# Loading x first: layer-norm constants and columns issued by ScalarE, positions second to last

**Trace summary.** One profiled execution on the slowest core, in us unless ns is written; L12 is line 12 of the kernel. 1 busy time (PEld: TensorE's weight loads), 2 busy tenths in 40 slices (PEclk: granted clock), 3 DMA queues, 4 the chain that ended last, 5 costly groups with the idle time before them and its releaser, 6 DMA issues.

```text
span 391.7 us, 6133 instructions; the slowest of 8 cores (381.3 to 391.7 us)
## 1 busy us (share of the span) xinstructions
PE 350.9 (90%) x2453; PEld 203.4 (52%) x2464; DVE 231.3 (59%) x583; ACT 154.9 (40%) x264; POOL 51.0 (13%) x86
## 2 busy tenths in 40 slices
PE   6899858987799799899997898999999999998996
PEld 4676757536586345532332264344654322386874
DVE  2526693299643564887677536774267766128663
ACT  3231460436122324446565642421443657520222
POOL 4001089200000000612122200000030000000000
PEclk9898995899559979999998999999999999999999
DMA  7999930000000000000000011000000000000000
GB/s 161 329 312 273 318 112 0 1 2 0 5 0 2 1 0 2 1 0 3 0 2 0 3 42 68 0 0 0 0 2 0 2 0 1 3 0 2 2 0 27
DMA packets 8048, 16.37 MB, mean 42 GB/s; under 512 B 3186, under 2 KB 5715, under 8 KB 7380
## 3 DMA queue, kind: packets, MB, share of 16 engines
q1 hardware_dynamic: 8020, 15.99, 13.8%
HBM read 15.72 MB, written 0.26 MB: 41 GB/s over the span
## 4 chain that ended last, share of the span: by engine, by line
PE 61%; DVE 27%; ACT 7%; issue 4%; DMA 1%; SPq 0%; DVEq 0%
PE banks L1255 8%; PE banks L332 8%; PE banks L1197 5%; PE banks L1279 4%; PE banks L1236 3%; PE banks L348 3%; DVE banks L1406 3%; PE banks L352 2%; PE banks L1491 2%; PE banks L1492 2%; ACT rstd L365 2%; DVE bias_parts L2110 2%; DVE sq L375 2%; PE banks L538 1%; PE banks L672 1%
## 5 line engine op out<-in xcount | busy, mean ns | idle before, releaser
L332 PE MATMUL banks<-zerosb_wide,zerosb 128*128 128x256 bf16 x669 | 91.2, 286 | 1.3 <-POOL zerosb_wide L2185 1.3
L332 PEld LDWEIGHTS banks<-zerosb_wide,zerosb 128*128 128x128 bf16 x669 | 67.6, 104 | 23.7 <-issue 9.1
L1255 PE MATMUL banks<-wide 128*64 128x512 f32 (+3 forms) x192 | 41.1, 518 | 0.6 <-ACT rstd L1300 0.5
L1316 ACT ACTIVATE wide<-banks 128x1024 f32<-128x1024 f32 (+3 forms) x48 | 38.2, 809 | 8.6 <-PE banks L1236 8.3
L1406 DVE CUSTOM_DVE_ANT_0 banks<-banks,const 128x128 f32<-128x128 f32 (+3 forms) x64 | 30.7, 511 | 10.9 <-PE banks L1279 10.3
L1197 PE MATMUL banks<-tiles,f 128*128 128x512 bf16 x89 | 24.3, 385 | 4.4 <-DVE tiles L1152 1.3
L1279 PE MATMUL banks<-tiles 128*128 128x512 bf16 (+4 forms) x95 | 24.3, 334 | 3.8 <-DVE small L1406 3.0
L1409 DVE TENSOR_REDUCE small<-banks 128x1 f32<-128x512 f32 x32 | 20.5, 686 | 6.4 <-PE banks L1279 6.2
L362 ACT ACTIVATE sq<-banks 128x256 f32<-128x256 f32 x18 | 6.9, 385 | 40.5 <-PE banks L348 40.2
L375 DVE TENSOR_TENSOR sq<-banks,rstd 128x256 f32<-128x256 f32 x18 | 6.8, 420 | 26.1 <-ACT rstd L368 26.1
L1279 PEld LDWEIGHTS banks<-tiles 64*128 64x128 bf16 (+1 forms) x96 | 7.4, 94 | 25.8 <-DVE small L1406 12.2
(11 more groups left out here) (445 smaller groups left out, 595.3 us busy)
## 6 DMA issues: line engine op xcount, KB each, us to landing
f<-in_L_ffn_f SPq DMA_DIRECT2D x1, 2048.0 KB, 14.9
f<-in_f_down SPq DMA_DIRECT2D x1, 2048.0 KB, 21.6
turned<-in_f_turned SPq DMA_DIRECT2D x1, 1728.0 KB, 17.0
wide<-in_stack_const SPq DMA_DIRECT2D x1, 1536.0 KB, 8.1
wide<-in_wmod SPq DMA_DIRECT2D x1, 1152.0 KB, 9.2
wide<-in_mask SPq DMA_DIRECT2D x1, 1024.0 KB, 5.2
wide<-in_spread SPq DMA_DIRECT2D x1, 512.0 KB, 19.2
wide<-in_L_attn_Wv SPq DMA_DIRECT2D x1, 512.0 KB
```

The source lines that it names most:

```text
L332: nc.tensor.matmul(ps[place["bank"]][:, 0:256], zerosb[:], zerosb_wide[:], start=True, stop=True)
L1255: i = nc.tensor.matmul(ps[PV_BANK][64 * half:64 * half + 64, o:T], values[:, c:c + 64], exps[:, ring(v).start + half, o:T], start=v % (ste ...
L1316: nc.scalar.activation(exps[:, ring(t), o:T], banks[:, t_banks(t), o:T], ACT.Exp).then_inc(sem("att_exp"), 1)
```

**Old kernel.**

| what | before |
|---|---|
| time of the slowest core, median of 2 runs | 392.87 us (391.4 to 394.33) |
| the profiled execution: its time, its span | 393.46 us, 391.7 us |
| spans of the 8 cores | 381.3 to 391.7 us |
| PE, DVE, ACT, POOL busy | 90%, 59%, 40%, 13% |
| GB/s moved, first six slices of 9.8 us | 161, 329, 312, 273, 318, 112 |
| KB of the groups behind one another on the queue: wide (Wv, bv row, earlier), f2 weights, qk3 | 512 + 4 + 448, 1728, 128 |
| KB of x, of the positions | 256, 2 |

**Reference program.**

```python
mod = (_silu(L0_c) @ L0_wmod).reshape(L0_c.shape[0], 6, 1, -1)
...
h = _layernorm(x, axis=-1) * (1 + ca) + sa
x = x + ga * _L0_attn_ref(h, L0_attn_Wq, ...)
h = _layernorm(x, axis=-1) * (1 + cb) + sb
x = x + gb * _L0_ffn_ref(h, L0_ffn_controller, L0_ffn_f1, L0_ffn_f2, L0_ffn_bias)
...
# the last layer's block
def rope(t, pos):
    inv = 1.0 / ROPE_BASE ** (jnp.arange(0, hd, 2, dtype=jnp.float32) / hd)
    f = pos[:, None, :, None].astype(jnp.float32) * inv
    emb = jnp.concatenate([f, f], axis=-1)
    cos, sin = (jnp.cos(emb), jnp.sin(emb))
```

**Patch.** Three groups leave their places in SyncE's list. x becomes the first copy; the layer-norm constants, the columns and the bias row are issued by ScalarE, ahead of its table load; the positions move behind the third layer's query and key weights, ahead of the last group only.

```diff
         loads = {
-            "pos_in": [(pos_i, d["positions"])],
-            "ln_consts_in": [const_part("center", "freq")],
             "x_in": [(X[:], d["x"])],
-            "columns_in": [(columns[:], d["columns"]), (bias_row[:, 0:384], d["bias_row"])],
             "wmod0_in": [(wmod[:, 0], d["wmod"][:, 0])],
             "a0_in": [(wkv0[:], d["kv0"]), (wq0[:], d["L0_attn_Wq"]), const_part("same16", "group8")],
...
             "wide_in": [(wv3_wide, d["L3_attn_Wv"]), (bv3_row, d["bv3_row"]), (raw_earlier, d["earlier"])],
             "f2_in_w": [(turned[:], d["f2_turned"])],
             "a3_in": [(wqk3[:], d["qk3"])],
+            "pos_in": [(pos_i, d["positions"])],
             "f3_in": [...],
         }
+        loads_act = {
+            "ln_consts_in": [const_part("center", "freq")],
+            "columns_in": [(columns[:], d["columns"]), (bias_row[:, 0:384], d["bias_row"])],
+        }
...
         @block.scalar
         def _(act):
+            for group, copies in loads_act.items():
+                for dst, src in copies:
+                    act.dma_start(dst, src).then_inc(sem(group), 16)
             log_exp_tables()
             loaded(act, "columns_in")
```

More of the change, by code:

```diff
@@ L2067, in build @@
             "a3_in": [(wqk3[:], d["qk3"])],
+            "pos_in": [(pos_i, d["positions"])],
             "f3_in": [(wqkv4[:], d["qkv4"]), (wo4[:], d["L3_ffn_wo"]), (w14[:], d["L3_ffn_w1"]), (w24[:], d["L3_ffn_w2"].rearrange("(f p) d -> p f d", p=128))],
         }
+        loads_act = {
+            "ln_consts_in": [const_part("center", "freq")],
+            "columns_in": [(columns[:], d["columns"]), (bias_row[:, 0:384], d["bias_row"])],
+        }
         def loaded(engine, group):
-            engine.wait_ge(sem(group), 16 * len(loads[group]))
+            engine.wait_ge(sem(group), 16 * len((loads if group in loads else loads_act)[group]))
         def prep():
```

**After the run.** Run time went up by 2.1%.

The changed kernel takes 401.15 us (median of 11 runs, 397.67 to 404.7) against 391.93 us for the kernel before (10 runs, 390.62 to 394.99). The ratio is 1.0212, 95% interval 1.0167 to 1.0257; it leaves out runs in a slower state of the chip, which the two medians do not (without them the changed kernel's median is 400.69 us). The change made the kernel slower by about 8 us.

A forecast was written before the change was run, and what follows sets the result against it. Bound by x at the head and the positions' angles: 55.2 + 8.4 gives 63.6, plus about 1 and 1.97, the copy near 66.2, 6.4 us late; 392.9 + 6.4 gives 399.3. Predicted 399.0 us, range 393.5 to 402.5.

The forecast's parts named there:

- When they land: Positions behind the wide group and 1,856 KB more: they land near 51.5 us, while VectorE stands from about 44.7.
- 45.97 and 5.8: Landing of the positions: the wide group's last copy releases GpSimd at 45.97; 1,856 KB at 318 GB/s take 5.8 us more.
- GpSimd's memset holds the angles: Rotary angles on VectorE: GpSimd's memset, 0.9 us earlier, runs from 49.9 to 55.2 and holds them until 55.2.
- About 1 us for GpSimd's casts behind the memset: Between angles and turned matmuls: GpSimd's casts that follow the memset add about 1 us to 63.6.
- 1.97 us for the turned matmuls: Turned matmuls on TensorE, behind the angles: they take 1.97 us, so the copy of 59.76 starts near 66.2.
- A gain of 0.9 us at the head from x first: Head: x issued at 0.81 instead of 1.72 gains at most 0.9 us up to about 45 us; ScalarE's groups land about as early.
- its 6.4 us: Copy of 59.76, behind the turned matmuls: starts near 66.2, 6.4 us late, on the path that sets the end.
- 8.4: Angles' first cast to the turned matmuls: 8.4 us, where it took 9.15 with 0.8 held by GpSimd's cast.

**Why the prediction was right or wrong.**

It forecast 399.0 us, some 6 us slower, with 393.5 to 402.5 as its range; the kernel took 401.15 us, a ratio of 1.0212, which is about 8 us. The cause was the one it named; three of its terms missed, one of them in the direction.

The main cause: **the positions, moved from the head of SyncE's queue behind all but its last group, land too late for VectorE, which makes the rotary angles from them in the middle of the second block (f0), whose evictions on ScalarE wait for the sine of those angles.** With the positions alone put back early the time was 392.33 us, no measurable difference to the kernel before (392.18 us in the same runs); with the positions alone moved late it was 403.49 us (on six cores they landed some 3 us later still there, which stays unexplained).

- **When they land.** The prediction worked out 51.5 us from the bytes ahead of them and the rate of the transfers (its own terms, 45.97 and 5.8, make 51.8). On the eight cores the cast that waits for the landing starts at 51.1 to 53.0 us. This step held.
- **GpSimd's memset holds the angles.** The prediction took it from a cast that had run for 5.01 us beside the same memset. This step held too: after, a cast of four elements took 4.80 us on the slowest core, and on core 0 a later step of the chain took 5.30. Of the eight cores only core 6 had no such hold; there the memset came after the angles. But the prediction let the memset, and with it the hold, end at 55.2 us, because of its gain at the head; on the slowest core it ended at 57.66. With GpSimd's memset and casts made to wait for the angles the kernel took 397.46 us, a ratio of 1.0128 instead of 1.0212. So the hold is a part of the loss, some 3 us, and what comes with the late landing, the 5.3 us that stay, the larger one. The Trainium skill, page "SBUF — State Buffer", section "Who interferes with whom", says that VectorE, in its modes that use both port pairs, and GpSimd exclude each other for a whole instruction. The trace agrees: the cast ended with the memset, after 4.80 us.
- **About 1 us for GpSimd's casts behind the memset.** This term was too small. Once the memset was over, the angles took 6.4 us on the slowest core (57.71 to 64.09) where the whole chain had taken 3.3 (45.58 to 48.91, 0.7 of it held, where the prediction says 0.8): almost every step of 0.17 to 0.20 us became one of about 0.53, in time with GpSimd's casts. That is some 3.9 us instead of 1. About 1.4 of it came back, as the sine, which before had stood 1.4 us behind the angles, now followed them at once (64.11).
- **1.97 us for the turned matmuls.** These 16 transposes of what ScalarE has evicted follow the sine. This term was too small too. They took 3.65 to 3.68 us on seven of eight cores: TensorE had been without work for 9.7 to 14.9 us ahead of them, and the granted clock was 0.50, the lower of its two levels, from 68 to 80 us on the slowest core. Only core 6, whose gap was 1.41 us, still had 1.97.
- **A gain of 0.9 us at the head from x first.** This step failed, in its direction. x did come first, and the first matmuls started 1.1 us earlier (mean of the cores). But the prediction took it that the groups on ScalarE's queue would land about as early. The bias row, issued there 0.94 us earlier than before, was in use 1.7 us later (8.08 against 6.37 us, means), and the first projection started 1.9 us later. ScalarE's exponential waits for that row and stands ahead of the first layer norm's squares in its program. The trace shows that the small transfer took longer while SyncE had already issued more bulk; that the bulk is the reason wasn't tried. The page "DMA: Bandwidth & Descriptors" of the Trainium skill, section "Issuing engines are not separate DMA queues", says that transfers of all issuing engines run on the same 16 DMA engines and that a second issuer saves only issue time. The trace agrees in so far as what ScalarE issued sooner did not land sooner: the constants, issued at 0.81 instead of 1.25 us, took 4.2 us to land instead of 3.1 (the slowest cores). By itself the late head doesn't show in the time: it stayed in the kernel with the positions put back early, at a ratio of 1.002 (0.9979 to 1.0062). In the changed kernel it reaches the angles: GpSimd's memset, which the prediction put 0.9 us earlier, began 0.8 us later (53.25 against 52.42, means).
- **The sum.** The prediction's terms end the turned matmuls at 66.6 us (55.2, 8.4, 1 and 1.97). On the slowest core they ended at 72.14, or 5.6 later: 2.5 from the later end of the memset, 1.4 net from GpSimd's casts, 1.7 from the low clock. The prediction then took its 6.4 us from VectorE's first copy behind them, at 66.2; why 66.2, its terms don't show. Before, that copy had waited for VectorE's bias casts (the last ran from 59.14 to 59.73, the copy started at 59.76), and it did so again (70.46 to 71.06, then 71.08). f0's sum was added to x 10.1 us late on the mean of the cores (74.69 against 64.56). At the end the mean span was 7.5 us longer (394.7 against 387.2). Some 2.6 us were given back on the way, 1.5 of them by the end of the next block (128.91 against 120.27 us there). What gave them back wasn't tried and stays open. So the forecast came close partly by luck: terms that were too small met a give-back that it had not counted.

**What to carry to other kernels.**

Place a load in the queue by when its first user runs, not by when the last layer needs the result: here 2 KB for the last block's rotary embedding were wanted near 46 us and landed near 52, which cost the kernel 8 us. Before a load is moved back, follow its first user to what waits for it in turn, and look at what that user will run beside at the new time; here it slid into a memset of another engine, and the matmuls behind it into a low clock. Nor did a second issuing engine make a small transfer earlier by itself: the bias row was in use 1.7 us later, beside more bulk from the first queue, and it held up everything that stood behind its user in ScalarE's program.

**What the runs showed of the hardware that was not expected.**

- A cast of 4 elements on each of 128 partitions, 0.16 us alone, took 4.80 us beside a GpSimd memset that only writes, about as long as a cast of 256 elements had taken before (5.01); and tiny operations beside a run of GpSimd casts took about 0.53 us each instead of 0.17 to 0.20.
- A 1.5 KB transfer, issued 0.94 us earlier as the last of three on a second engine's queue, was in use 1.7 us later (mean of the cores), while the first engine had issued more bulk. Why isn't shown.
